# Eight cores, attention and feed forward: divisions and stores of attention's groups moved in the order of work, twelve extra products

**Profile.** How to read it: one execution, slowest core, us unless ns; L and a number is a source line. 1 busy time by engine, 2 the same in 40 slices (tenths; PEclk the granted TensorE clock), 3 DMA queues, 4 the chain that set the end, 5 groups by cost and what they waited for, 6 DMA issues and landing times. The chain is left out here.

```text
span 421.1 us, 5653 instructions; the slowest of 8 cores (414.2 to 421.1 us)
## 1 busy us (share of the span) xinstructions
PE 365.1 (87%) x1842; PEld 256.5 (61%) x1842; DVE 265.5 (63%) x472; ACT 176.8 (42%) x324; POOL 186.6 (44%) x191
## 2 busy tenths in 40 slices
PE   0889998989899999999997599899998997269796
PEld 0779897868788888889895444333333322147584
DVE  3477678777435471745263357788989948268472
ACT  1351220554224332413032226788777777026070
POOL 2557857439003130312031536523689771427631
PEclk9999999999999999999999655599999999759899
DMA  6699994053955668320106702979964431455041
GB/s 141 156 232 277 257 250 119 2 193 93 358 121 135 169 152 253 126 76 0 40 11 201 177 11 76 231 207 268 242 183 97 111 105 44 101 213 199 0 151 50
DMA packets 28449, 61.38 MB, mean 146 GB/s; under 512 B 5238, under 2 KB 5366, under 8 KB 27648
## 3 DMA queue, kind: packets, MB, share of 16 engines
q1 hardware_dynamic: 26260, 56.07, 47.8%
q10 hardware_dynamic: 2160, 4.96, 4.2%
HBM read 51.76 MB, written 9.61 MB: 146 GB/s over the span
## 5 line engine op out<-in xcount | busy, mean ns | idle before, releaser
L1507 DVE TENSOR_REDUCE att_nmax<-att_psS 128x1 f32<-128x512 f32 x128 | 79.9, 683 | 21.5 <-PE att_psS L1437 21.5
L1368 ACT ACTIVATE att_pt<-att_psB 128x512 f32<-128x512 f32 x128 | 70.1, 601 | 22.5 <-PE att_psB L1448 14.3
L1437 PE MATMUL att_psS<-att_qk 56*128 56x512 f32 x128 | 57.5, 538 | 10.3 <-DMA att_qk<-att_lay 5.5
L1448 PE MATMUL att_psB<-att_qk 56*128 56x512 f32 x128 | 54.9, 507 | 2.0 <-ACT att_pt L1368 2.0
L1437 PEld LDWEIGHTS att_psS<-att_qk 56*128 56x128 f32 x128 | 24.4, 214 | 50.8 <-DVE att_nmax L1507 29.8
L764 POOL TENSOR_TENSOR moe_hid<-moe_hid,cwb 128x512 f32<-128x512 f32 (+1 forms) x15 | 19.5, 1305 | 79.8 <-DVE moe_hid L1030 56.0
L412 PE MATMUL mix_psY<-mix_kv,mix_skew 128*128 128x288 f32 (+3 forms) x256 | 46.8, 340 | 2.7 <-POOL mix_kv L264 1.3
L412 PEld LDWEIGHTS mix_psY<-mix_kv,mix_skew 128*128 128x128 f32 x256 | 42.6, 200 | 7.7 <-POOL mix_kv L264 1.7
L1258 POOL TENSOR_TENSOR att_qk<-att_mrow,ident 4x512 fp32r<-4x512 f32 x32 | 33.0, 1031 | 31.7 <-ACT att_mrow L1325 30.4
L1030 DVE TENSOR_TENSOR moe_hid<-moe_psU,moe_act_g 128x512 f32<-128x512 f32 (+1 forms) x18 | 10.7, 600 | 35.5 <-issue 19.7
L831 ACT ACTIVATE moe_act_g<-moe_psG 128x512 f32<-128x512 f32 (+1 forms) x18 | 9.4, 525 | 56.1 <-PE moe_psG L858 56.1
(11 more groups left out here) (314 smaller groups left out, 861.5 us busy)
## 6 DMA issues: line engine op xcount, KB each, us to landing
mix_skew<-taps_pad SPq DMA_DIRECT2D x28, 256.0 KB, 10.3
att_qk<-att_lay SPq DMA_DIRECT2D x32, 224.0 KB
gu_raw<-in_moe_gu SPq DMA_DIRECT2D x4, 1536.0 KB, 9.0
ffn_gu_raw<-in_ffn_gu SPq DMA_DIRECT2D x16, 256.0 KB, 6.7
ffn_gu_raw<-in_ffn_gu SPq DMA_DIRECT2D x8, 512.0 KB, 6.4
moe_dn_raw<-in_moe_dn SPq DMA_DIRECT2D x4, 768.0 KB, 8.9
att_lay<-moe_k_hi SPq DMA_DIRECT2D x12, 256.0 KB, 7.6
cwb<-cw_rows SPq DMA_DIRECT2D x12, 256.0 KB
```

The lines of the kernel that those rows point to most:

```text
L1368: act.activation(pt[:, e % PTS, k, 1 - j, :], psB[(8 * e + i) % 3][:], ACT.Exp).then_inc(exp_ok, 1)
L1437: pe.matmul(psS[n % 3][:], operand(u, j, 0)[:, cols], operand(u, j, 1), start=True, stop=True).then_inc(s_ok, 1)
L1448: pe.matmul(psB[n % 3][:], operand(e, 1 - j, 1)[:, cols], operand(e, 1 - j, 0), start=True, stop=True).then_inc(b_ok, 1)
L1507: dve.tensor_reduce(nmax[:, u % 2, j * P // 2 + k:j * P // 2 + k + 1], psS[n % 3][:], AX.X, ALU.max, negate=True).then_inc(max_ok, 1)
```

**Old kernel.**

- median of 3 runs: 423.89 us (422.2 to 425.43)
- profiled execution, its own time: 422.84 us
- its span on the slowest core (core 0): 421.1 us
- spans of all cores: 414.2 to 421.1 us
- PE / DVE / ACT / POOL busy: 87% / 63% / 42% / 44%
- DMA issues `att_qk<-att_lay` on SPq: x32, 224.0 KB

**Task.**

```python
x = x + tanh(g_xattn[0]) * conv_mix(ctx, ctx, layernorm(x))
x = x + tanh(g_ffn[0]) * moe(layernorm(x))
# L1 attention: 16 heads of 16 channels, 512 x 512 scores in each
q, k, v = Wq @ layernorm(x) + bq, Wk @ ctx + bk, Wv @ ctx + bv
amap = softmax(mask * (q.T @ k) / 4 - (1 - mask) * 1e6) * mask
x = x + tanh(g_xattn[1]) * (amap @ v)
# L1 feed forward: 4 experts, each takes every fourth row
gate, up = split(layernorm(x)[:, e::4] @ gate_up[e])
x = x + tanh(g_ffn[1]) * ((silu(gate) * up) @ down[e])
```

**Patch.** On SyncE the repeated factors are read two units sooner (at i == 4 of step 2g + 6 for group g), the factors written one unit sooner, the rows stored two units sooner. GpSimd divides group g in unit 2g + 9, behind the split of that unit, where it was unit 2g + 10 ahead of the split. VectorE inverts in unit 2g + 7 at i == 4, where it was unit 2g + 8 at i == 2. The denominators' load stays at the end of step 2g + 4. In the feed forward GpSimd takes each root behind the next sum, and TensorE does twelve 128x512 products into a bank that is overwritten later.

```diff
@@ -1210,6 +1210,8 @@
                     if i == 0 and 1 <= e < UNITS - SLOTS + 1:
                         sp.wait_ge(b_ok, 8 * e)
                         fill(sp, e - 1 + SLOTS)
+                    if i == 4 and e % 2 == 0 and 3 <= e // 2 < BY_DMA + 3:
+                        repeated(e // 2 - 3)
                     for _ in range(0 if e < 2 else 2 if i == 4 and e < 6 else 1):
                         if n == FE + 6 * LB:
                             break
@@ -1219,16 +1221,12 @@
                         sp.wait_ge(b_ok, 8 * e + i + 1)
                         load(n)
                         n += 1
-                    if i == 0 and e % 2 == 0 and 4 <= e // 2 < BY_DMA + 4:
-                        repeated(e // 2 - 4)
                 if e % 2 == 0 and 2 <= e // 2 < BY_DMA + 2:
                     denominators(e // 2 - 2)
-                if e % 2 == 0 and 3 <= e // 2 < BY_DMA + 3:
-                    factors(e // 2 - 3)
-                if e % 2 == 1 and 4 <= e // 2 < BY_DMA + 4:
-                    store(e // 2 - 4)
-            repeated(BY_DMA - 1)
-            store(BY_DMA - 1)
+                if e % 2 == 1 and 2 <= e // 2 < BY_DMA + 2:
+                    factors(e // 2 - 2)
+                if e % 2 == 1 and 3 <= e // 2 < BY_DMA + 3:
+                    store(e // 2 - 3)
             ffn["sync"](sp)
 
         @block.gpsimd
@@ -1295,13 +1293,13 @@
                 if u == 2:
                     pool.memset(yT[:, 0], 0.0).then_inc(yT0_ok, 1)
                     pool.memset(yT[:, 1:, 0:BY_DMA % TURNED], 0.0).then_inc(yT0_ok, 1)
-                if u >= 10 and u % 2 == 0:
-                    outputs((u - 10) // 2)
                 if 8 <= u < 8 + LB:
                     split("gu", u - 8)
                 if 12 <= u < 12 + LB:
                     split("dn", u - 12)
-            for g in range((UNITS - 10) // 2, BY_DMA):
+                if u >= 9 and u % 2 == 1:
+                    outputs((u - 9) // 2)
+            for g in range((UNITS - 8) // 2, BY_DMA):
                 outputs(g)
             ffn["gpsimd"](pool)
 
@@ -1499,8 +1497,8 @@
                 for i in range(8):
                     k, j = divmod(i, 2)
                     n = 8 * u + i
-                    if i == 2 and u >= 8 and u % 2 == 0:
-                        invert((u - 8) // 2)
+                    if i == 4 and 7 <= u < 7 + 2 * BY_DMA and u % 2 == 1:
+                        invert((u - 7) // 2)
                     dve.wait_ge(s_ok, n + 1)
                     if u >= 2:
                         dve.wait_ge(mt_ok, u - 1)
@@ -1517,7 +1515,6 @@
                 dve.wait_ge(rmT_ok, n)
                 dve.tensor_tensor(yT[:, 1:, g % TURNED], turned[:, :, :, 0:HD], rmT[:].unsqueeze(3).broadcast_to((P, LB, GH, HD)), ALU.mult).then_inc(yT_ok, 1)
 
-            invert(BY_DMA - 1)
             divided(GROUPS - 3)
             ffn["second_gates"](dve, (0, 1))
             divided(GROUPS - 2)
@@ -1532,6 +1529,7 @@
 
     ident, mhalf, th, x, xa = m["ident"], m["mhalf"], m["th"], f["x"], f["xa"]
     SETS = 3
+    SPARE = 12
     sb = lambda n, sh, dt=F32: ctx.enter_context(nc.sbuf_tensor(f"ffn_{n}", sh, dt))
     ps = lambda n: ctx.enter_context(nc.psum_tensor(f"ffn_{n}", [P, 512], F32))
     f["gu_hi"] += [sb(f"gu_hi{i}", [P, LB, 2 * FI], F32R) for i in (2, 1)][::-1]
@@ -1583,11 +1581,12 @@
         pool.wait_ge(f["x_in"], 16 * FE)
         f["rows_there"](pool)
         rows = slice(0, f["by_dma"])
-        for e in range(FE):
-            pool.tensor_tensor(x[rows, e, :], x[rows, e, :], xa[rows, e, :], ALU.add).then_inc(x0_ok, 1)
-        for e in range(FE):
-            pool.wait_ge(vare_ok, e + 1)
-            pool.tensor_tensor(rstd[:, e:e + 1], vare[:, e:e + 1], mhalf[:, e:e + 1], ALU.pow).then_inc(rstd_ok, 1)
+        for e in range(FE + 1):
+            if e < FE:
+                pool.tensor_tensor(x[rows, e, :], x[rows, e, :], xa[rows, e, :], ALU.add).then_inc(x0_ok, 1)
+            if e > 0:
+                pool.wait_ge(vare_ok, e)
+                pool.tensor_tensor(rstd[:, e - 1:e], vare[:, e - 1:e], mhalf[:, e - 1:e], ALU.pow).then_inc(rstd_ok, 1)
         for e in range(1, FE):
             for k in range(LB):
                 pool.wait_ge(dnhi_ok, LB * e + k + 1)
@@ -1702,7 +1701,10 @@
             if LB - 1 in ks:
                 mm.then_inc(down_ok, 1)
 
-
+        f["free"](pe)
+        pe.wait_ge(guhi_ok, LB)
+        for _ in range(SPARE):
+            pe.matmul(psD[1][:], part("gu_hi", 0)[:, 0, 0:P], part("gu_hi", 0)[:, 0, 0:FI], start=True, stop=True)
         turn(0)
         gate(0)
         turn(1)
```

**Estimate beforehand.** TensorE was taken as attention's busy engine, in lockstep at some 5.75 us a pair. Stalls of 18 us plus 4 for the half clock, less gains of 6.5, gave about +15 less some slack: 437 us, range 426 to 446.

**After the run.** The kernel now needs 10.9% more time.

| | median us | runs |
|---|---|---|
| before | 423.94 (422.2 to 425.43) | 4 |
| after | 469.87 (467.53 to 471.47) | 4 |

The ratio is 1.1093, with a 95% interval of 1.1019 to 1.1167; it is taken from the fast runs alone (runs in which no group of four cores was held at a lower clock), so it differs a little from the quotient of the medians, 1.108. The change made the kernel 45.9 us slower, where 13.1 us slower was forecast. All eight cores are slower: their spans are 454.1 to 469.6 us, against 414.2 to 421.1 us.

The account below looks back on a forecast made before the run.

Parts of the forecast that it names:

- SyncE's order of waits would stall VectorE: Attention, third group: its load, behind the first group's store, lands near 321.5 us, wanted at 313.5; VectorE stalls about 8 us.
- the load would land 2.3 us after its issue: SyncE in attention: the denominators' load lands about 2.3 us after issue, estimated from neighbouring issues.
- the 18 us forecast: Attention: sum of VectorE's stalls, about 8 us for the third group, then 5.7 and 4.3 us.
- the first two groups would not stall: Attention: the forecast counted stalls from the third group's load on, three in all, none for the groups before.
- the next two groups would close a loop of 17.9 and 16.5 us: Attention, after the third group: inversion through division, store and load takes 17.9 and 16.5 us against 12.2, adding 5.7 and 4.3.
- the half clock would cost 4 us in three stalls: TensorE in attention: clock halves about 3 us into idling, returns some 4 us after dense work; 4 us added.
- Gains of 6.5 us at the end: End of attention and feed forward: last group's chain, earlier first root and twelve spare products together save about 6.5 us.
- The last group's chain: End of attention: repeated factors, division, store and first sum start about 3 us nearer to attention's end.
- The root itself: Feed forward: the first root no longer waits behind all four sums of 4.92 us, gaining 1.8 us.
- The twelve products: Head of the feed forward: spare products fill 2.8 of 10.4 idle us and may save up to 2 us of half clock.
- About 2 us taken off for slack: Whole kernel: the net of about +15 us was lowered by some slack that the forecast couldn't see, giving 437 us.

**Why the prediction was right in direction and wrong in size.**

The main cause of the outcome is one 8 KB load, the softmax denominators of a group, that reached VectorE 3.9, 14.4, 9.6 and 10.6 us late. VectorE asked for it six slots sooner than before (a pair has eight slots), and it came no sooner, or later, for two reasons. From the third group on SyncE issued it behind a store that waits for GpSimd's division, and for the groups that waited it took 6.3 to 8.7 us to land, behind 256 KB transfers. Of the longest wait, 14.4 us, 6.3 us passed before the issue and 8.2 after. VectorE waits in order, and TensorE behind it, so 38.5 us of waits went straight into the time. About 10.4 us more went into slower pairs behind the waits, where TensorE's clock was at half, and 1.2 us into pairs that are longer by the new order even with the clock whole. Kernel before 423.94 us, changed kernel 469.87 us; with only SyncE's order mended (this load first in its step, the stores behind it) it took 422.65 us, no different from before, and VectorE waited 0.5 us.

- **That SyncE's order of waits would stall VectorE: right.** The forecast said that the store of a divided group, now written ahead of the next denominators' load, would hold that load behind GpSimd's division. The trace shows the division ending at 323.22 us, the stores from 323.25 and the load at 328.71. From the copy of pair 9's maxima to the load's issue 12.8 us were measured and 12.9 forecast (319.2 us for the issue, less 306.29 us for the copy in the kernel before). With the stores and the repeated read put behind the load, and nothing else, the kernel took 433.2 us.
- **That the load would land 2.3 us after its issue: wrong, and the step that failed.** It took 8.2 us for the third group, 6.3 and 8.7 us for the next two. That is 16.2 us more than forecast, and with the first group's unforeseen wait of 3.9 us it makes 20.1 of the 20.5 us by which the waits were longer than the 18 us forecast. The 2.3 us were called an estimate from neighbouring issues, and no row showed them. The kernel before had the right number: it issued this load at 285.45 us and VectorE, which waited 0.6 us for it, began to invert at 294.54, 9.1 us later:

```profile
285.45 0.59 SPq L1181 DMA_DIRECT2D att_den<-att_osb  x1
...
294.54 0.25 DVE L1491 RECIPROCAL att_rden<-att_den 128x16 f32<-128x16 f32 x1 [0.59 <-DMA att_den<-att_osb]
```

With the load put ahead of its step's 256 KB transfers it landed in 2.25 us, so the short figure exists, here at the head of its step. The page "DMA: Bandwidth & Descriptors" of the Trainium skill, section "Queues, rings and completion order", says that each DMA engine consumes its descriptors in ring order; the two landing times agree with it. The same page, section "Anatomy of one DMA — SWDGE (gpsimd) path", gives a fixed part of about 2.0 us for a transfer issued from GpSimd; this one is issued from SyncE, and its 2.25 us at the head of its step lies close to that.
- **That the first two groups would not stall: wrong for the first.** There no division stands ahead of the load at all, and 8.2 us of landing alone made VectorE wait 3.9 us. With VectorE's inversion put back to its old place, six slots later, that wait was gone.
- **That the next two groups would close a loop of 17.9 and 16.5 us: right in kind, wrong in size.** The inversions came 24.3 and 25.3 us apart. The difference is the landing, 4 to 6 us more than forecast, and the half clock. Forecast stalls 8, 5.7 and 4.3 us, measured 14.4, 9.6 and 10.6.
- **That the half clock would cost 4 us in three stalls: wrong, about 10.4 us behind four stalls.** That is by how much longer pairs 6 to 15 took, waits taken out, than in the kernel with SyncE's order mended and the clock whole (65.8 less 55.4 us). Behind the first group's wait of 3.9 us the clock was at half too (0.50 from 298 to 304 us). The forecast took the time to come back from the head of the feed forward, 4 us. In attention the clock was still 0.50 8 us after TensorE had resumed (from 338 us; 0.85 in the window from 346 us).
- **Gains of 6.5 us at the end: half of that, 3.2 us.** The last group's chain gave 2.1 us where 3 were forecast. The root itself started 1.66 us sooner, as forecast (1.8), but GpSimd's next sum now runs beside VectorE's normalisation, which took 1.39 us instead of 0.55 us, so that TensorE's first transpose is 0.73 us sooner. The twelve products filled 3.1 us of idle time, but the clock fell to half afterwards all the same (0.60 in the window from 423 us), and gave back little of the 2 us (some 0.4 us, the rest of the 3.2). The feed forward's part alone measured 0.9972 of the kernel before (0.9938 to 1.0007).
- **About 2 us taken off for slack: without a reason.** The forecast's terms add up to some 439 us, and 437 us was said. No run shows such slack.

The three repairs don't add: stores and repeated read behind the load took 36.7 us back, VectorE's inversion six slots later 36.0 us, the load ahead of its step's large transfers 28.7 us, and the first and the third together 47.2 us. They all feed slack to the same deadline, and a wait can't go below zero.

**What to carry to other kernels.**

Where one instruction is moved sooner, look at each transfer that it waits for and read its time from issue to use in the trace, in the place where it stands; don't price it by its bytes. Then list what stands ahead of its issue on the same in-order engine: a store written ahead of a load carries the store's wait into the load. A small load with a deadline goes to the head of its step, ahead of the large prefetches. A stall of several microseconds on a kernel bound by TensorE costs more than itself: here some 10.4 us of slower work, with the clock at half, came on top of 38.5 us of waits.

**What the runs showed of the hardware that I had not expected.**

- The same 8 KB load (128 pieces of 64 bytes, between two tiles on the chip) took 2.25 us with only the four 32 KB stores issued just ahead of it, and 8.2 us with two fills of 224 KB, two 256 KB loads and a 256 KB repeated read issued in the 2.6 us ahead of it.
- TensorE's granted clock came back late in attention: 0.50 from about 326 to 346 us, with TensorE busy for all of the windows from 340 us. At the head of the feed forward it came back some 4 us after the gate's products had begun in the kernel before, and some 3 us after in the changed one. What differs in the work of the two stretches was not tried.
- At the head of the feed forward the clock fell to half even with the idle stretches cut to 1.7 and 1.8 us, between them four transposes of 0.66 us in all, where before there were 10.4 us of idle.
- VectorE's normalisation, 128x512 within the chip's memory, took 1.39 us beside a GpSimd sum and 0.55 us without, on each of the eight cores. The page "SBUF — State Buffer" of the Trainium skill, section "SBUF: two separate sides", says that VectorE and GpSimd contend for one shared pair of ports: of a GpSimd instruction and a VectorE instruction that runs in a 2-port mode or has two inputs in that memory, whichever starts first holds the pair for its whole instruction. The trace agrees in direction: GpSimd's sum starts at 418.19 and ends at 419.45, and the normalisation is recorded from 418.34 to 419.73, so it ends 0.28 us after the sum. The next one is recorded from 422.11 to 422.90, 0.29 us past the end of the next sum (421.35 + 1.26 us). Whether the normalisation runs in a 2-port mode no run here shows.
